# A vision layer with a mixture of experts: routed experts first, shared experts last

## The edit

The weights are laid out with the 16 routed experts first (0 to 15) and the two shared ones last (16 and 17), and `drain`, the index of an output piece, follows. The two shared experts are still summed in PSUM and added once, now as the last step. The first step takes a gate. The issue orders of TensorE, VectorE, ScalarE and GpSimd are rewritten for this, in the attention stage too. The core of the diff:

```diff
         def drain(e, p):
-            return NP * max(0, e - NSHARED + 1) + p
+            return NP * min(e, NROUTED) + p
...
         def add_expert(e, p):
...
-                if d == NP:
+                if d == 0:
                     dve.wait_ge(r_gate, 1)
...
-                    if e < NSHARED:
+                    if e >= NROUTED:
                         last = nc.vector.tensor_tensor(h[r, i, :], y, h[r, i, :], ALU.add)
                     else:
-                        one = slice(e - NSHARED, e - NSHARED + 1)
+                        one = slice(e, e + 1)
...
         def down(e, p):
-                both = range(NSHARED) if e < NSHARED else (e,)
+                both = range(NROUTED, NEXP) if e >= NROUTED else (e,)
...
     # VectorE's order, start of the expert stage
-            for n in range(0, 5):
-                act_low(n)
-            router_less_max()
+            act_low(0)
+            router_less_max()
+            for n in range(1, 5):
+                act_low(n)
+            top_gates()
+            add_expert(0, 0)
+            add_expert(0, 1)
             act_low(5)
+            add_expert(0, 2)
+            add_expert(1, 0)
             act_low(6)
-            add_expert(1, 0)
             add_expert(1, 1)
             add_expert(1, 2)
-            top_gates()
             add_expert(2, 0)
+            act_low(7)
...
     # TensorE's order, start of the expert stage
             project_out(4)
+            up(0)
+            turn_norm(8)
+            up(1)
+            up(2)
             route(0)
-            turn_norm(8)
-            for n in range(0, 4):
-                up(n)
+            route(1)
             turn_norm(9)
-            for n in range(1, 5):
-                route(n)
-            up(4)
-            up(5)
-            down(1, 0)
+            route(2)
+            up(3)
+            up(4)
+            route(3)
+            route(4)
+            up(5)
+            down(0, 0)
+            down(0, 1)
+            down(0, 2)
             up(6)
+            down(1, 0)
+            for n in range(7, 10):
+                up(n)
             down(1, 1)
             down(1, 2)
...
     # TensorE's order, end
+            for n in range(31, 36):
+                up(n)
             down(14, 0)
-            up(32)
             down(14, 1)
             down(14, 2)
-            up(33)
-            up(34)
             down(15, 0)
             down(15, 1)
-            up(35)
             down(15, 2)
-            down(16, 0)
-            down(16, 1)
-            down(16, 2)
             down(17, 0)
             down(17, 1)
             down(17, 2)
...
-    ups = np.concatenate([np.asarray(L0_ffn_shared_up), np.asarray(L0_ffn_routed_up)])
-    downs = np.concatenate([np.asarray(L0_ffn_shared_down), np.asarray(L0_ffn_routed_down)])
+    ups = np.concatenate([np.asarray(L0_ffn_routed_up), np.asarray(L0_ffn_shared_up)])
+    downs = np.concatenate([np.asarray(L0_ffn_routed_down), np.asarray(L0_ffn_shared_down)])
```

More of the change, by code:

```diff
@@ L400, in _ @@
                 qkv_low(n)
-            for n in range(0, 9):
+            for n in range(0, 10):
                 sine(n)
@@ L406, in _ @@
             normalise(1, 1)
-            for n in range(9, 12):
-                sine(n)
+            sine(10)
             normalise(2, 0)
+            sine(11)
             normalise(2, 1)
@@ L532, in _ @@
             inv_std(1)
+            qkv_high(1)
             keep_tokens(0)
-            qkv_high(1)
             inv_std(2)
+            inv_std(3)
+            qkv_high(2)
             turned_high(0)
             keep_tokens(1)
-            qkv_high(2)
             keep_tokens(2)
@@ L541, in _ @@
             turned_high(2)
-            inv_std(3)
             qkv_high(3)
             keep_tokens(3)
+            turned_high(3)
             inv_std(4)
+            wo_high()
+            keep_tokens(4)
             swap(0)
[L547 to L550, removed]
             keep_v(0)
-            turned_high(4)
-            swap(2)
-            swap(3)
+            for n in range(1, 4):
+                swap(n)
             keep_v(1)
             keep_v(2)
-            for n in range(4, 8):
+            swap(4)
+            turned_high(4)
+            for n in range(5, 8):
                 swap(n)
@@ L561, in _ @@
             swap(8)
+            swap(9)
             exps(0, 1)
             exps(1, 0)
+            exps(1, 1)
             keep_v(4)
             keep_v(5)
-            exps(1, 1)
+            swap(10)
             keep_pT(0, 0)
-            swap(9)
+            exps(2, 0)
             keep_pT(0, 1)
-            swap(10)
             heads_high(0, 0)
-            heads_high(0, 1)
             swap(11)
             keep_pT(1, 0)
+            heads_high(0, 1)
+            exps(2, 1)
             keep_pT(1, 1)
-            exps(2, 0)
-            exps(2, 1)
             heads_high(1, 0)
@@ L582, in _ @@
             exps(3, 0)
+            exps(3, 1)
+            exps(4, 0)
             heads_high(2, 0)
             heads_high(2, 1)
-            exps(3, 1)
-            exps(4, 0)
+            keep_pT(3, 0)
+            keep_pT(3, 1)
+            inv_std(5)
             exps(4, 1)
[L588 to L592, removed]
             heads_high(3, 0)
             heads_high(3, 1)
+            turned_high(5)
+            exps(5, 0)
+            keep_turned(5)
+            exps(5, 1)
+            inv_std(6)
             keep_pT(4, 0)
-            keep_turned(5)
-            inv_std(6)
             keep_pT(4, 1)
+            inv_std(7)
+            turned_high(6)
             heads_high(4, 0)
-            exps(5, 1)
-            turned_high(6)
+            heads_high(4, 1)
             keep_pT(5, 0)
             keep_pT(5, 1)
-            inv_std(7)
             keep_turned(6)
-            heads_high(4, 1)
+            turned_high(7)
             high_parts(0)
+            keep_turned(7)
+            heads_high(5, 0)
             high_parts(1)
-            turned_high(7)
-            heads_high(5, 0)
             heads_high(5, 1)
@@ L613, in _ @@
             high_parts(3)
-            keep_turned(7)
             inv_std(8)
@@ L619, in _ @@
             turned_high(9)
+            gelu(1)
             keep_turned(8)
             keep_turned(9)
-            for n in range(1, 7):
+            for n in range(2, 5):
                 gelu(n)
@@ L625, in _ @@
             high_parts(4)
+            for n in range(5, 9):
+                gelu(n)
             high_parts(5)
-            gelu(7)
             high_parts(6)
-            for n in range(8, 13):
+            for n in range(9, 13):
                 gelu(n)
[L631 to L635, removed]
+            for n in range(7, 10):
+                high_parts(n)
+            for n in range(13, 16):
                 gelu(n)
             high_parts(10)
+            for n in range(16, 19):
+                gelu(n)
             high_parts(11)
-            for n in range(18, 23):
+            for n in range(19, 23):
                 gelu(n)
@@ L642, in _ @@
             high_parts(13)
-            gelu(23)
+            for n in range(23, 27):
+                gelu(n)
             high_parts(14)
-            for n in range(24, 28):
-                gelu(n)
             high_parts(15)
-            for n in range(28, 31):
+            for n in range(27, 30):
                 gelu(n)
@@ L651, in _ @@
             high_parts(17)
-            for n in range(31, 36):
+            for n in range(30, 36):
                 gelu(n)
@@ L846, in _ @@
             split_added()
-            norm_stats(0)
-            norm_stats(1)
+            for n in range(0, 3):
+                norm_stats(n)
             norm_apply(0)
-            norm_stats(2)
+            norm_stats(3)
             norm_apply(1)
@@ L853, in _ @@
             turned_low(0)
-            norm_stats(3)
+            norm_apply(3)
             turned_low(1)
             turned_low(2)
-            norm_apply(3)
             norm_stats(4)
             norm_apply(4)
+            turned_low(3)
+            wo_low()
             cosine(0)
@@ L862, in _ @@
             rope_add(0)
-            wo_low()
+            rope_add(1)
             cosine(2)
-            turned_low(3)
+            cosine(3)
+            rope_add(2)
+            rope_add(3)
+            cosine(4)
             turned_low(4)
[L867 to L870, removed]
             cosine(5)
@@ L875, in _ @@
             less_max(0, 0)
+            cosine(7)
             less_max(0, 1)
             rope_add(6)
+            rope_add(7)
             less_max(1, 0)
-            cosine(7)
+            less_max(1, 1)
+            inv_sum(0, 0)
             cosine(8)
-            inv_sum(0, 0)
-            rope_add(7)
-            less_max(1, 1)
+            cosine(9)
+            rope_add(8)
             inv_sum(0, 1)
+            rope_add(9)
             inv_sum(1, 0)
-            rope_add(8)
             inv_sum(1, 1)
-            cosine(9)
             less_max(2, 0)
```

(183 more changed lines are left out.)

## The program it belongs to

```python
up_s   = einsum('th,seh->tse', xt, shared_up)             # 2 shared experts, 256 -> 128
shared = einsum('tse,she->th', gelu(up_s), shared_down)   # 128 -> 256
probs  = softmax(xt @ router_w.T)                         # 16 routed experts
topk_p, topk_i = top_k(probs, 4)
gate   = zeros_like(probs).at[token, topk_i].add(topk_p)
up_r   = einsum('th,reh->tre', xt, routed_up)
routed = einsum('tre,rhe->th', gelu(up_r) * gate[:, :, None], routed_down)
h      = h + shared + routed
```

## Baseline

| what | value |
|---|---|
| median of 3 runs | 157.64 us (157.21 to 158.39) |
| the profiled execution's own time | 157.14 us |
| its span in the profile | 155.4 us |
| TensorE matmul, busy | 147.8 us (95%) |
| VectorE, busy | 117.6 us (76%) |
| ScalarE, busy | 101.9 us (66%) |
| GpSimd, busy | 61.6 us (40%) |
| share of the chain that ended last: PE / DVE / DMA / ACT | 75% / 8% / 5% / 5% |
| granted TensorE clock, mean | 0.997 |

### One profiled run, no edit

One profiled execution on the slowest core, in us unless ns is written; L12 is line 12 of the kernel. 1 busy time (PEld: TensorE's weight loads), 2 busy tenths in 40 slices (PEclk: granted clock), 3 DMA queues, 4 the chain that ended last, 5 costly groups with the idle time before them and its releaser, 6 DMA issues.

```text
span 155.4 us, 3279 instructions
## 1 busy us (share of the span) xinstructions
PE 147.8 (95%) x1089; PEld 138.3 (89%) x1089; DVE 117.6 (76%) x370; ACT 101.9 (66%) x290; POOL 61.6 (40%) x50
## 2 busy tenths in 40 slices
PE   6999989999999999999979999999999999999990
PEld 1887688899989998998969999999999999999990
DVE  0036886997887599758675656799999995999993
ACT  0304989964999988999785295995462934755310
POOL 0004898347748773244129100270532452235000
PEclk9999999999999999999999999999999999999998
DMA  5999900000000049960000000000000000000004
GB/s 154 347 375 370 371 20 0 0 0 2 6 0 0 0 141 422 418 245 0 2 0 4 0 0 0 0 4 2 2 0 4 0 2 0 0 4 0 4 2 156
DMA packets 5747, 11.88 MB, mean 76 GB/s; under 512 B 914, under 2 KB 3682, under 8 KB 5602
## 3 DMA queue, kind: packets, MB, share of 16 engines
q1 hardware_dynamic: 4434, 9.91, 17.2%
q10 hardware_dynamic: 1296, 1.75, 3.2%
HBM read 11.05 MB, written 0.61 MB: 75 GB/s over the span
## 4 chain that ended last, share of the span: by engine, by line
PE 75%; DVE 8%; DMA 5%; ACT 5%; SPq 3%; issue 2%; POOL 0%; DVEq 0%; POOLq 0%
PE bank L1027 62%; DMA wqkv_sb<-w_qkv 5%; DVE h L817 4%; PE bank L1144 4%; PE bank L1116 4%; PE bank L1132 2%; PE bank L1051 2%; ACT probs L487 2%; PE bank L1168 1%; PE bank L1071 1%; SPq L241 1%; SPq L238 1%; SPq L338 1%; ACT wqkv_hi L433 1%; ACT probsT L496 1%
## 5 line engine op out<-in xcount | busy, mean ns | idle before, releaser
L394 POOL TENSOR_TENSOR exp_lo<-ffn_sb,exp_hi 128x512 fp32r<-128x512 f32 x18 | 23.3, 1301 | 42.1 <-ACT exp_hi L509 42.0
L817 DVE SCALAR_TENSOR_TENSOR h<-bank,gate,h 128x256 f32<-128x256 f32 (+1 forms) x80 | 32.5, 473 | 1.5 <-PE bank L1027 1.3
L1027 PE MATMUL bank<-exp_lo,act_hi 128*128 128x256 f32 (+1 forms) x90 | 25.3, 281 | 0.0
L1027 PE MATMUL bank<-exp_hi,act_lo 128*128 128x256 f32 (+1 forms) x90 | 25.2, 280 | 0.0
L1027 PE MATMUL bank<-exp_hi,act_hi 128*128 128x256 f32 (+1 forms) x90 | 25.2, 280 | 0.0
L797 DVE TENSOR_TENSOR act_lo<-act,act_hi 128x256 fp32r<-128x256 f32 (+1 forms) x36 | 18.9, 548 | 4.9 <-ACT act_hi L521 4.5
L378 POOL TENSOR_TENSOR swapped<-swapped,sin_sb 128x592 f32<-128x592 f32 x12 | 17.8, 1485 | 11.3 <-ACT swapped L476 11.3
L1027 PE MATMUL bank<-hnT_hi,exp_hi 128*128 128x256 f32 (+1 forms) x72 | 21.8, 303 | 0.0
L1027 PE MATMUL bank<-hnT_hi,exp_lo 128*128 128x256 f32 (+1 forms) x72 | 21.5, 299 | 0.0
L1027 PE MATMUL bank<-hnT_lo,exp_hi 128*128 128x256 f32 (+1 forms) x72 | 21.5, 298 | 0.0
L518 ACT ACTIVATE act<-bank 128x256 f32<-128x256 f32 (+1 forms) x36 | 15.1, 419 | 9.2 <-PE bank L1027 9.0
(11 more groups left out here) (92 smaller groups left out, 371.1 us busy)
## 6 DMA issues: line engine op xcount, KB each, us to landing
ffn_sb<-w_ffn SPq DMA_DIRECT2D x6, 768.0 KB, 9.1
wqkv_sb<-w_qkv SPq DMA_DIRECT2D x4, 512.0 KB, 8.5
wo_sb<-w_o SPq DMA_DIRECT2D x1, 1024.0 KB, 11.0
x_sb<-xT ACTq DMA_DIRECT2D x3, 192.0 KB, 5.0
x_sb<-xT SPq DMA_DIRECT2D x3, 192.0 KB, 5.0
out<-h SPq DMA_DIRECT2D x2, 256.0 KB, 2.1
wp_sb<-wpT SPq DMA_DIRECT2D x3, 128.0 KB, 4.1
wp_sb<-wpT ACTq DMA_DIRECT2D x3, 128.0 KB, 5.3
```

The costliest lines, as they stand in the source:

```text
L394: nc.gpsimd.tensor_tensor(exp_lo[:, e % SPLIT_RING, :], ffn_sb[:, e, :], exp_hi[:, e % SPLIT_RING, :].bitcast(F32), ALU.subtract).then_inc ...
L817: last = nc.vector.scalar_tensor_tensor(h[r, i, :], y, gate[r, i, one], h[r, i, :], ALU.mult, ALU.add)
L1027: last = nc.tensor.matmul(ps, a, b, start=(n == 0 and m == 0), stop=(n == len(pairs) - 1 and m == 2 and not more))
```

## On the chip

Run time went down by 0.6%.

| | before | after |
|---|---|---|
| median, 20 runs each | 157.56 us (157.14 to 158.40) | 156.88 us (155.99 to 157.49) |
| ratio to before | 1 | 0.994 (95% interval 0.9925 to 0.9956) |
| the profiled execution's own time / its span | 157.14 / 155.4 us | 156.44 / 154.6 us |
| TensorE matmul, busy | 147.8 us | 147.6 us |
| VectorE, busy | 117.6 us | 114.1 us |

The kernel became 0.6% faster. Every ratio here is taken over the undisturbed executions and is not the quotient of the two medians; the only disturbed ones were two of the twelve of the last experiment, of 294.73 and 823.2 us. Where a gain in microseconds is worked out from a ratio, the text says so.

A forecast was written before the change was run, and what follows sets the result against it. The prediction took TensorE to bound the expert stage: 1.1 us gained at the end less 0.5 us lost at the front, net 0.6 us, with attention neutral, gave 157.0 us, range 155.3 to 158.7.

The forecast's parts named there:

- TensorE bounds the expert stage, and its work does not change: Expert stage: the chain stays on TensorE's matmuls from 92.79 us for 50.72 us; every matmul stays in place.
- The last addition will end about 0.5 us after TensorE instead of 1.6: End of the expert stage: with both shared experts last, VectorE catches up with TensorE, gaining 1.1 us.
- TensorE may stand 0.5 us for a split queued behind the router: Front of the expert stage: TensorE fills most of the wait with ups but may lose about 0.5 us.
- Gates at 99.2 us, the first bank free at 100: Front of the expert stage: estimated times, as no bank can now be emptied without gates; before, gates were complete at 103.06.
- The way to the other side: Near 100 us: late gates hold banks and splits, TensorE stands about 2.5 us instead of 0.5; time 159.0 us.
- The reordered issues in attention are neutral: Attention stage: the many reordered issues were taken to change the time by nothing.

The follow-up runs named there:

- the last experiment: The kernel after with VectorE's splits of units 1 and 2 issued ahead of the router's subtraction of the maximum: 157.27 us over all twelve executions, ratio 0.9964 to the kernel before.

## Looking back

### Why the prediction was right, and where it was off

What made the kernel faster, 157.56 to 156.88 us, is first of all the end of it: VectorE's last addition now ends 0.74 us after the start of TensorE's last matmul instead of 1.86 us. This gain of 1.12 us is partly paid back by a stretch of matmuls that is 0.58 us longer (63.75 to 64.33 us), and the reordered attention stage adds 0.41 us. The three make 0.95 us, as the ratio of 0.994 does.

- *TensorE bounds the expert stage, and its work does not change.* Right: 147.8 and 147.6 us busy.
- *The last addition will end about 0.5 us after TensorE instead of 1.6, a gain of 1.1 us on the path.* Right, in size and cause. The lag, counted from the start of the last matmul, fell by 1.12 us; with only the expert stage changed it fell by the same, with only the attention stage changed it stayed at 1.86. The cause is the double step: a routed step costs VectorE 2.0 us against TensorE's 1.75, the step of two shared experts 1.7 against 3.5. With the shared experts still last, but added one after the other, the lag was 1.44 us and the ratio to the kernel before 1.0041 instead of 0.994, 1.6 us more. Moving the last ups (the first products of an expert) and VectorE's splits of their results forward without changing which step is last made the kernel before slower, by a ratio of 1.0095, and left a lag of 1.94 us.
- *TensorE may stand 0.5 us for a split queued behind the router.* Right: it stood 0.45 us for the split of the fifth unit. But this term is not a loss that can be had back by itself: with two splits put ahead of the router's subtraction the stand was gone, another of 0.81 us appeared some six microseconds later, and the ratio was 0.9964 instead of 0.994.
- *Gates at 99.2 us, the first bank free at 100.* Off by 1.3 us on the safe side: gates at 97.85 us, the first addition began at 98.00. In the kernel before one small subtraction in the chain to the gates lasted 1.17 us, in the kernel after 0.24, which is 0.93 of it; the rest stays open. The way to the other side, that late gates hold TensorE for 2.5 us near 100 us, did not come: in the kernel after TensorE stood 0.45 us near 95.6 us and no more after that.
- *The reordered issues in attention are neutral.* Wrong, and the step of the prediction that failed. The term was put at nothing without a reason; alone they gave 0.41 us (ratio 0.9974, interval 0.9958 to 0.9991). The profiles agree in direction: from a matmul that stands ahead of the first transposes in both orders to the last output projection it took 72.23 to 72.50 us in the three profiles with the old orders and 72.01 to 72.39 us in the four with the new ones, 0.25 us less on average. Where it comes from stays open. One candidate stood in the trace before: TensorE waited 0.82 us for a normalised tile near 80.6 us, and the new orders issue the output projection that this tile comes from sooner. The wait is gone with them. But with the orders changed only from the first output projection on, it was gone too and the kernel was slower (ratio 1.0047), with new waits of 0.31 and 0.79 us for the softmax. So the late moves gain nothing without the early ones, and which early move pays was not tried.

The sum forecast was 1.1 - 0.5 = 0.6 us from the expert stage and nothing from attention. Measured with the expert stage alone: 0.57 us by the ratio. The whole change moved the medians by 0.68 us and the ratio by 0.6%, or 0.95 us. The likeliest time, 157.0 us, was near because the term left out was small, not because it was nought; that much was luck.

The *Perfetto Trace Analysis* page of the Trainium skill, section *Optimization Strategy*, says that the most contended engine can change over time within a kernel, and that interleaving such regimes may help, besides optimizing within each. Of the first half this case is an example: VectorE is busy for 76% of the span before, yet for 9.82 of the 10 us from 140 on, and a shift of its work there shortened the end by 1.12 us.

### What to carry to other kernels

Where a busy consumer drains a busy producer, compare the two per step, and put the step with the most producer time per unit of consumer time last: the lag of the consumer at the end is then paid only for that step. Watch how many steps with the slower consumer stand behind the last of the producer's other work (here the ups). With the last five ups gathered ahead of four gated steps, the banks filled, both engines stood, and the kernel lost 1.5 us; gathered ahead of two gated steps and the double one, as in the kernel after, no stand of TensorE shows there. And a wait seen in a profile is worth its length only if nothing that it held back collides with something else: try it, as with the 0.45 us here, which went and brought a stand of 0.81.

### What the hardware showed that was not expected

A small subtraction on VectorE whose two inputs both lie in SBUF (128x80) took 0.24 us with GpSimd idle, and 1.27 us when, with two splits put ahead of the router's subtraction, it began 0.12 us after GpSimd had begun a subtraction of 1.29 us: it ended at 99.40 us, 0.10 after GpSimd. In the kernel before the same instruction took 1.17 us, from 101.62 to 102.79 us, beside two GpSimd splits that ended at 102.69. In the kernel after GpSimd began 0.44 us behind it, and it took 0.24 us. The page *SBUF — State Buffer* of the Trainium skill, section *Who interferes with whom*, says that a VectorE instruction with two SBUF inputs contends with a GpSimd instruction that reads SBUF, and that the issue order decides who waits. These traces agree: the one that came second waited for nearly the whole of the other. The waiting counts as busy time of the instruction, with no idle time in front of it. VectorE's splits, with two inputs in SBUF as well, show the same: one of 128x336 took 0.51 us at 143.85 us in the kernel after, and 1.09 us at 142.49 us in the kernel before, where GpSimd's own split ran from 141.92 to 143.21 us.

Its effect was that a weight slot that came free about half a microsecond sooner made the chain to the gates 1.03 us longer.
